# Second product of a pair accumulated onto the first in PSUM, in a convolution after group normalisation

### Which function is being tuned?

```python
# x: (32, 256, 64, 64) float32, weight: (256, 256, 3, 3) float32
def _gn(v, G=32, eps=1e-5):          # group normalisation over 8 channels x 64 x 64
    g = v.reshape(B_, G, C_ // G, H_, W_)
    m = jnp.mean(g, axis=(2, 3, 4), keepdims=True)
    s = jnp.var(g, axis=(2, 3, 4), keepdims=True)
    return ((g - m) / jnp.sqrt(s + eps)).reshape(v.shape)

x = x + conv3x3(_gn(x), weight)      # padding 1, computed by FFT in the reference
```

### What does the change do?

The two products of a pair now go to one bank: the first is copied out by ScalarE (`copy_first`, already scaled by 2 or 4), then the second is accumulated onto it, and ScalarE copies the bank again (`copy_sum`) as the sum. VectorE makes the difference from those two copies, in SBUF. TensorE's order within a unit becomes A first products, B first products, A second, B second. The pairs take banks 0 to 3 and the end terms banks 4 to 7, where all shared six before. The order of the lists of ScalarE and VectorE changes too: `copy_first` of A comes after the E0 and E5 copies, `minus_high` of the next B stands between the two `keep_inner`, `rows_a` stands before A's differences, and the adds to x are done by channel half. The first unit of all keeps its products apart, in two banks, and VectorE joins them.

```diff
-    PAIR_BANKS = (((0, 1), (2, 3)), ((4, 5), (0, 1)))
-    END_BANKS = ((2, 3), (4, 5))
+
+    PAIR_BANK = ((0, 1), (2, 3))
+    END_BANKS = ((4, 5), (6, 7))
+    BANKS = 8
     N_U = 10
 
...
             def copy_first(u, k, c):
-                bank = prod[:, PAIR_BANKS[k][c][0], :]
-                slot = ((x_done, 2 * u - 1) if c == 0 else (pair_read, 4 * u)) if k == A else \
-                    (pair_read, 4 * u + c + 1)
+
+                slot = (x_done, 2 * u - 1) if k == A else (pair_read, 4 * u + c - 1)
                 wait_all(act, (first_done, 4 * u + 2 * k + c + 1), slot)
-                ins = nc.scalar.activation(first[:, c, 0, :], bank, ACT.Copy, scale=unsc[:, 0, c:c + 1])
-                if k == B:
-                    ins = nc.scalar.activation(first[:, c, 1, :], bank, ACT.Copy, scale=unsc[:, 1, c:c + 1])
-                ins.then_inc(first_ready, 1)
+                nc.scalar.activation(first[:, k, c, :], prod[:, PAIR_BANK[k][c], :], ACT.Copy,
+                                     scale=unsc[:, 1 if k == A else 3, c:c + 1]).then_inc(first_ready, 1)
+
+            def copy_sum(u, k, c):
+                free = (fours_added, 2 * u + c - 1) if k == A else (rows_added, 2 * u + c + 1)
+                wait_all(act, (pair_done, 4 * u + 2 * k + c + 1), free)
+                apart = isinstance(u, int) and u == 0
+                bank = prod[:, END_BANKS[c][k] if apart else PAIR_BANK[k][c], :].rearrange(
+                    "p (t w) -> p t w", w=W)
+                nc.scalar.activation(sumdiff[:, c, :, 0, :], bank, ACT.Copy,
+                                     scale=unsc[:, 0, c:c + 1]).then_inc(sum_copied, 1)
 
             def keep_inner(u, c, summed=0):
                 b0 = END_BANKS[c][0]
                 m = prod[:, b0:b0 + 2, :].rearrange("p j (s n) -> p j s n", s=2)
                 f = kept(c)[:, :, :].rearrange("p j (s n) -> p j s n", s=2)
                 wait_all(act, (inner_done, 2 * u + c + 1), (sums_ready, summed),
-                         (pair_read, 4 * u + 3) if c == 0 else (x_done, 2 * u))
+                         (pair_read, 4 * u + 2) if c == 0 else (x_done, 2 * u))
                 nc.scalar.activation(f[:, :, 0, :], m[:, :, 1, :], ACT.Copy, scale=unsc[:, 2, c:c + 1])
                 nc.scalar.activation(f[:, :, 1, :], m[:, :, 0, :], ACT.Copy,
                                      scale=unsc[:, 0, c:c + 1]).then_inc(inner_kept, 1)
@@ -292,36 +302,41 @@
                 u = 2 * i + h
                 stats = not last
                 ahead = not (last and h == 1)
-                if h == 0 and stats:
-                    add_up(i + 1, 1 - par, 0, 0, 2 * u)
-                copy_first(u, A, 0)
                 minus_high(u, E0)
                 if h == 1 and stats:
                     root_up(i + 1)
                 high(u, E0)
                 if h == 0 and stats:
-                    add_up(i + 1, 1 - par, 0, 1, 2 * u)
-                copy_first(u, A, 1)
+                    add_up(i + 1, 1 - par, 0, 0, 2 * u)
+                copy_first(u, A, 0)
                 minus_high(u, E5)
                 if h == 1 and stats:
                     norm_edges(i + 1, 0)
                     norm_rows(i + 1, 1 - par, 0, 0)
                 high(u, E5)
+                if h == 0 and stats:
+                    add_up(i + 1, 1 - par, 0, 1, 2 * u)
+                copy_first(u, A, 1)
                 if h == 1 and stats:
                     norm_rows(i + 1, 1 - par, 0, 1)
+                copy_first(u, B, 0)
                 if h == 0 and stats:
                     add_up(i + 1, 1 - par, 1, 0, 2 * u)
-                copy_first(u, B, 0)
+                copy_first(u, B, 1)
+                copy_sum(u, A, 0)
+                if h == 0 and stats:
+                    add_up(i + 1, 1 - par, 1, 1, 2 * u)
+                copy_sum(u, A, 1)
                 if ahead:
                     minus_high(u + 1, A)
                     high(u + 1, A)
-                if h == 0 and stats:
-                    add_up(i + 1, 1 - par, 1, 1, 2 * u)
-                copy_first(u, B, 1)
+                copy_sum(u, B, 0)
+                copy_sum(u, B, 1)
                 keep_inner(u, 0)
+                if ahead:
+                    minus_high(u + 1, B)
                 keep_inner(u, 1, 4 * (i + 2) if h == 0 and stats else 0)
                 if ahead:
-                    minus_high(u + 1, B)
                     high(u + 1, B)
                 if h == 0 and stats:
                     square_up(i + 1, 1 - par, 0)
...
-            def pair(u, k, c, first_unit=False):
-                if first_unit and c == 0:
+            def point(u, k, b, c, first_unit=False):
+                if first_unit and b == 0 and c == 0:
                     pe.wait_ge(u_ready, 2 * k + 2)
                 halves = first_unit and k == A and c == 0
-                if c == 0 and not halves:
-                    wait_all(pe, (hi_ready, 4 * u + k + 1), fine_ready(u, k))
-                if k == A:
-                    free = (pair_read, 4 * u) if c == 0 else (end_read, 2 * u - 1)
-                else:
-                    free = (end_read, 2 * u) if c == 0 else (pair_read, 4 * u + 1)
-                wait_all(pe, free)
+                if b == 0:
+                    if c == 0 and not halves:
+                        wait_all(pe, (hi_ready, 4 * u + k + 1), fine_ready(u, k))
+                    wait_all(pe, (sum_copied, 4 * u + 2 * k + c - 3))
+                elif not first_unit:
+                    wait_all(pe, (first_ready, 4 * u + 2 * k + c + 1))
                 hi, lo = (v[:, k, :].rearrange("p (c t j w) -> p c t j w", c=CH, t=TILES, j=2)
                           for v in (v_hi, v_lo))
-                for b in range(2):
-                    bank = prod[:, PAIR_BANKS[k][c][b], :].rearrange("p (t w) -> p t w", w=W)
-                    n = 0
-                    taps = [(kw, ci) for kw in (1, 0, 2) for ci in range(CH)]
-                    if halves:
-                        taps = [(kw, ci) for ci in range(CH) for kw in (1, 0, 2)]
-                    for kw, ci in taps:
-                        if halves and b == 0 and kw == 1:
-                            pe.wait_ge(lo_made, ci + 1)
-                        o0, o1 = max(0, 1 - kw), W - max(0, kw - 1)
-                        col = (kw * CH + ci) * C + c * P
-                        for w, v in ((u_hi, hi), (u_hi, lo), (u_lo, hi)):
-                            ins = nc.tensor.matmul(bank[:, :, o0:o1], w[:, 2 * k + b, col:col + P],
-                                                   v[:, ci, :, b, o0 + kw - 1:o1 + kw - 1],
-                                                   start=(n == 0), stop=(n == 3 * KW * CH - 1))
-                            n += 1
-                    ins.then_inc(first_done if b == 0 else pair_done, 1)
+                apart = first_unit and b == 1
+                bank = prod[:, END_BANKS[c][k] if apart else PAIR_BANK[k][c], :].rearrange(
+                    "p (t w) -> p t w", w=W)
+                n = 0
+                taps = [(kw, ci) for kw in (1, 0, 2) for ci in range(CH)]
+                if halves:
+                    taps = [(kw, ci) for ci in range(CH) for kw in (1, 0, 2)]
+                for kw, ci in taps:
+                    if halves and b == 0 and kw == 1:
+                        pe.wait_ge(lo_made, ci + 1)
+                    o0, o1 = max(0, 1 - kw), W - max(0, kw - 1)
+                    col = (kw * CH + ci) * C + c * P
+                    for w, v in ((u_hi, hi), (u_hi, lo), (u_lo, hi)):
+                        ins = nc.tensor.matmul(bank[:, :, o0:o1], w[:, 2 * k + b, col:col + P],
+                                               v[:, ci, :, b, o0 + kw - 1:o1 + kw - 1],
+                                               start=((b == 0 or apart) and n == 0),
+                                               stop=((b == 1 or first_unit) and n == 3 * KW * CH - 1),
+                                               skip_group_check=True)
+                        n += 1
+                ins.then_inc(first_done if b == 0 else pair_done, 1)
 
...
-                    wait_all(pe, (pair_read, 4 * u + 2 + c))
+                    wait_all(pe, (sum_copied, 3 + c) if first_unit else (end_read, 2 * u + c - 1))
...
-                pair(u, A, 0, first_unit)
-                pair(u, A, 1)
-                pair(u, B, 0, first_unit)
-                pair(u, B, 1)
+
+                for k, b in ((A, 0), (A, 1), (B, 0), (B, 1)) if first_unit else ((A, 0), (B, 0), (A, 1), (B, 1)):
+                    for c in range(CH):
+                        point(u, k, b, c, first_unit)
                 inner(u, first_unit)
                 outer(u)
 
...
-            def gather_pair(u, k, c):
-                m = prod[:, PAIR_BANKS[k][c][1], :].rearrange("p (t w) -> p t w", w=W)
-                f = [first[:, c, b, :].rearrange("p (t w) -> p t w", w=W) for b in range(2)]
-                pos, neg, neg2 = (unsc[:, n, c:c + 1] for n in (0, 2, 3))
```

(82 more changed lines are left out.)

### What did one profiled run look like?

One profiled execution on the slowest core, in us unless ns is written; L12 is line 12 of the kernel. 1 busy time (PEld: TensorE's weight loads), 2 busy tenths in 40 slices (PEclk: granted clock), 3 DMA queues, 4 the chain that ended last, 5 costly groups with the idle time before them and its releaser, 6 DMA issues. The chain is left out here.

```text
span 2741.5 us, 40879 instructions
## 1 busy us (share of the span) xinstructions
PE 2679.9 (98%) x15396; PEld 1511.0 (55%) x15396; DVE 2557.5 (93%) x2607; ACT 2123.0 (77%) x1868; POOL 220.6 (8%) x266
## 2 busy tenths in 40 slices
PE   3999999999999999999999999999999999999998
PEld 2455555555555555555555555555555555555555
DVE  8999999999999999999999999999999999999997
ACT  6877787777877878787777778878778777887773
POOL 0000000000000000000000000000000000000000
PEclk7999999999999999999999999999999999999999
DMA  3665665766756757656667567566566576575653
GB/s 134 143 170 117 169 164 120 175 153 131 176 138 144 174 112 172 169 116 171 155 128 176 141 142 173 135 148 171 123 161 171 116 172 162 122 176 135 149 115 92
DMA packets 73963, 405.36 MB, mean 148 GB/s; under 512 B 8208, under 2 KB 8208, under 8 KB 40848
## 3 DMA queue, kind: packets, MB, share of 16 engines
q0 software_dynamic: 36720, 133.71, 36.6%
q1 hardware_dynamic: 37152, 270.81, 26.2%
HBM read 136.58 MB, written 134.22 MB: 99 GB/s over the span
## 5 line engine op out<-in xcount | busy, mean ns | idle before, releaser
L411 PE MATMUL prod<-v_hi,u_hi 128*128 128x504 f16 (+1 forms) x3072 | 1168.2, 380 | 27.6 <-DVE v_lo L582 24.1
L411 PE MATMUL prod<-v_lo,u_hi 128*128 128x504 f16 (+1 forms) x3072 | 1168.1, 380 | 0.0
L411 PE MATMUL prod<-v_hi,u_lo 128*128 128x504 f16 (+1 forms) x3072 | 1167.9, 380 | 0.0
L265 ACT ACTIVATE v_lo<-item 128x2048 f16<-128x2048 f32 x255 | 487.1, 1910 | 365.4 <-DVE item L557 218.3
L424 PE MATMUL prod<-v_hi,ue_hi 128*128 128x256 f16 x2048 | 559.8, 273 | 12.7 <-ACT first L288 10.2
L424 PE MATMUL prod<-v_lo,ue_hi 128*128 128x256 f16 x2048 | 559.6, 273 | 0.0
L424 PE MATMUL prod<-v_hi,ue_lo 128*128 128x256 f16 x2048 | 559.5, 273 | 0.0
L411 PEld LDWEIGHTS prod<-v_hi,u_hi 128*128 128x128 f16 x3072 | 301.0, 98 | 385.8 <-issue 25.9
L411 PEld LDWEIGHTS prod<-v_hi,u_lo 128*128 128x128 f16 x3072 | 301.1, 98 | 364.4 <-issue 2.2
L411 PEld LDWEIGHTS prod<-v_lo,u_hi 128*128 128x128 f16 x3072 | 301.1, 98 | 356.9 <-issue 1.4
L269 ACT ACTIVATE v_hi<-item 128x2048 f16<-128x2048 f32 x255 | 484.3, 1899 | 0.0
(11 more groups left out here) (101 smaller groups left out, 2323.8 us busy)
## 6 DMA issues: line engine op xcount, KB each, us to landing
xbuf<-in_x_dram SPq DMA_DIRECT2D x128, 1024.0 KB, 6.6
out_dram<-xbuf SPq DMA_DIRECT2D x128, 1024.0 KB, 4.2
v_lo<-item POOLq DMA_DIRECT2D x255, 512.0 KB, 5.9
xbuf<-in_L_conv_weight_dram SPq DMA_DIRECT2D x1, 1152.0 KB, 5.1
item<-in_L_conv_weight_dram SPq DMA_DIRECT2D x1, 1152.0 KB, 7.4
```

The lines of the kernel that those rows point to most:

```text
L265: nc.scalar.activation(v_lo[:, k, :], item[:, k % 2, :], ACT.Copy, scale=-1.0).then_inc(nhi_ready, 1)
L411: ins = nc.tensor.matmul(bank[:, :, o0:o1], w[:, 2 * k + b, col:col + P], v[:, ci, :, b, o0 + kw - 1:o1 + kw - 1], start=(n == 0), stop=(n ...
```

### How long did it take before?

| what | value |
|---|---|
| time, median of 3 runs (lowest to highest) | 2742.99 us (2741.58 to 2743.15) |
| the profiled execution's own time | 2743.33 us |
| its span | 2741.5 us |
| busy: TensorE, VectorE, ScalarE | 2679.9 us (98%), 2557.5 us (93%), 2123.0 us (77%) |
| granted TensorE clock, mean | 0.992 |
| a pair's matmul, start to start | 0.215 us; 18 of them to a product, 3.88 us |
| an end product's matmul, start to start | 0.11 us; 24 of them (2.63 us) to a channel half, inner or outer |
| first inner matmul of a unit with h = 1 | 1304.37 us; outer ones of c = 1 at 1312.2, next unit at 1314.8 |
| scalar_tensor_tensor of `gather_pair`, VectorE | 0.74 us (eight in a unit) |
| copy of one product, ScalarE | 0.67 us (six in a unit) |
| float16 copy of an item, ScalarE (`minus_high`, `high`) | 1.9 us, 1.8 start to start |
| last ScalarE normalised rows for `rows_a` of the next unit end | 1296.6 us |

### Faster or slower?

The edit cost 9.0% of the run time.

The changed kernel takes 2989.4 us (median of 5 runs, 2988.22 to 2989.91) against 2743.15 us: the ratio is 1.0898, 95% interval 1.0883 to 1.0913. That is 246 us more. It is slower, as forecast, and inside the forecast range but near its upper end; the forecast was 192 us more.

What follows compares the result with a forecast made beforehand. TensorE was taken to bound the kernel, 83 us per image. Stops of 3.6 + 3.2 us, less some overlap, made 6.4 us per image, about 192 us over some 30 images: 2743 + 192 = 2935 us, range 2840 to 3000.

Steps and rivals of the forecast that it cites:

- E0: Code item, not a run; first half: A's first copy comes behind both E0 copies (3.6), ready near 1333.1, wanted at 1330.3.
- E5: Code item, not a run; first half: the next first copy comes behind the E5 copies, ready near 1339, wanted at 1334.2.
- the matmuls are the same: On TensorE: the change alters no matmul, 480 per image in 83 us, so it can hardly gain.
- VectorE's saving and ScalarE's two more copies: Per half image: VectorE sheds four 0.74 us operations, ScalarE gains two 0.67 us copies; neither sets the end today.
- the order of work decides: New order of work: TensorE waits mid-pair for ScalarE's first copy; the second inner copy stands behind B's negated copy.
- the right chain: Second half of an image: B's rows end near 1312.8 instead of 1308.5; inner copy near 1315.8, wanted at 1312.2.
- the first half of an image where VectorE's loop turns: Every second image, first half: first copies ready near 1333.1 and 1339, wanted at 1330.3 and 1334.2; about 5 us lost.
- Where the loop does not turn: First half of the other images, without VectorE's 3.9 us gap: about 1.5 us lost, so 3.2 on average.
- the forecast's term: Second half of an image: TensorE stalls about 3.6 us, its outer products waiting for the late inner copy.
- Its sum: Whole kernel: 3.6 + 3.2, less some overlap, 6.4 us per image, about 192 us over some 30 images.
- the step that failed: TensorE's waits for late ScalarE copies, mid-pair and at outer products, were added up as the cost, 6.4 us per image.

### Why was the prediction right in its direction, and where it erred?

The main cause of the loss is the order of the three engines' lists, and not the accumulation in one bank: with the accumulation, the 8 banks and ScalarE's extra copies all kept, and only the lists reordered, the kernel took 2760.5 us instead of 2989.4, and 229 of the 246 us were gone. In that kernel TensorE finishes A's pair before B's, ScalarE copies A's products early, and VectorE adds A's products to x ahead of the next rows of A.

The largest idle time that the changed order makes is VectorE's, ahead of those rows. It has to wait there for the transfer that frees the E0 item's slot and for ScalarE's normalised rows. Before the change, the adds of A (one instruction of 4.4 us) and part of the combining filled this wait, and 17.6 us of idle time were left there in the whole kernel. After it the wait is empty, 395.3 us in all, and the adds come on top. Two runs, each with one step back from the 2760.5 us, show that either order alone is enough for a large loss: moving the rows of A ahead of the adds on VectorE gave 2976.4 us, and giving TensorE alone the changed order gave 3232.2 us. The second is not VectorE's loss only, for VectorE's adds stood at their old place in it: TensorE and ScalarE waited for each other, and 174 of its 472 us are added busy time of TensorE for the same matmuls, at a mean granted clock of 0.927 against 0.992.

The two orders hang together. In the changed order TensorE completes A's pair later than before by three products of 3.88 us for the first channel half (11.6 us) and by two for the second (7.8 us), so that A's adds have no input yet at their old place. That this is why VectorE's order had to change with TensorE's is argued from the lists. How much of the 246 us belongs to each list was not separated. Of ScalarE's order two parts were tried alone in the changed kernel: with A's first copies ahead of the E0 and E5 copies again it took 2933.1 us (56 us less), and with the two inner copies together again 2985.9 us (3.5 us less).

Point by point:

- The forecast held that the matmuls are the same and that VectorE's saving and ScalarE's two more copies would not set the end. This was right: VectorE's busy time fell by 152 us and ScalarE's rose by 76 us, and with all of this kept the reordered lists gave back 229 of the 246 us.
- It held that the order of work decides, and for the second half of an image it named the right chain: adds after the rows of A, then B's rows, then the negated copy. What it did not see is that VectorE also waits there for the transfer of E0, 356.0 us in 60 waits. How much of the loss that wait alone makes was not separated, for the normalised rows come right after it: in one such place 5.72 us of idle time were ended by the transfer and 1.18 us more by the normalised rows.
- For the first half of an image where VectorE's loop turns, it put TensorE's loss at some 5 us, in two waits for first copies. The trace has 2.84 and 2.00 us in one image and 1.19 and 2.00 us in the next such image. Where the loop does not turn it put it at 1.5 us; the trace has one of 1.60 us.
- For the second half it put TensorE's loss at 3.6 us, all of it ahead of the outer products, and the waits for first copies at nothing. In four images in a row (1400 to 1710 us) TensorE waited 0.39, 0.39, 2.07 and 2.08 us at the outer products, and 1.95, 1.95, 1.99 and 0.27 us for a first copy before that. Over the whole kernel the waits for inner copies come to 55.3 us, some 1.8 us per image, half of the forecast's term.
- Its sum, 192 us of TensorE stops, is close to the 175 us by which TensorE's idle time grew. But the step that failed is that these stops are the cost ("because TensorE now waits mid-pair for ScalarE's first copy"). With that wait taken away (the second product of each pair in a bank of its own, and the first one missing from the sums) the kernel took 2989.16 us, and with the inner copy put back ahead of the negated copy of B 2985.87 us, against 2989.4. In each case other waits took over: 125.2 + 54.5 us ahead of the end products in the one run, 182.3 us ahead of the pair products in the other. The lateness of single copies against TensorE's unbroken stream cannot be added up to the time, once VectorE and ScalarE, waiting for each other, need longer for an image than the stream does. The measured period is 91.4 us per image against 83 us of matmuls, 8.4 us where the forecast had 6.4. How long these two engines need for an image was never worked out from single rows, only measured; that the forecast's sum of stops came out within 54 us of the result is in part luck.
- The busy time of TensorE grew by 71 us, which the forecast left out. The mean granted clock went from 0.992 to 0.974, and at each stop a whole record of 0.38 us is counted, where in the stream the next one starts after 0.215 us. It sets nothing in this kernel: the chain that ended last has TensorE with 3%, and the run with the mid-pair wait taken away had a clock of 0.973 and the same time.

What is left open is the last 17.6 us of the reordered kernel against before (2760.5 against 2742.9). TensorE's idle time is 13 us above that of before, of which 12.3 us are waits for the first copies.

The Trainium skill, in "Perfetto Trace Analysis", section "Identifying the Most-Contended Engine", says that "The most-contended engine is the one with highest occupancy", to be optimised first, and that TensorE is to be judged by other measures than its matmul busy time, the busy share of its weight loads among them. Read so, the trace of the changed kernel puts VectorE first: 81% busy, against 74% for ScalarE and 51% for TensorE's weight loads, while its matmuls have 92%. The runs agree as to the engine: taking 121.5 us of TensorE's waits away changed nothing, and moving one call on VectorE was worth 216 us. But it was the place of the work in VectorE's list that counted and not its amount, which had fallen by 152 us in the slower kernel. The same page, section "Matmul Optimizations", advises using all 8 PSUM banks. No run here shows a gain from it: the kernel with 6 banks took 2743 us, the best one with 8, which differs in more than the banks, 2760.5 us.

### What carries over to other kernels?

When several engines work through fixed lists, ask for each list what an engine does while it must wait, and whether a change moves work out of that place; such a wait, left empty twice per image at some 6 us each, came to 395 us of VectorE's idle time here, while 152 us of saved VectorE time gave nothing. Follow the loop of waits once around, and compare its length with the busiest engine's stream, before adding up that engine's stops. When stops are taken away and come back elsewhere with about the same total, and the time stays, the engine only follows.

### What did the runs show of the hardware that was not expected?

A short idle time of TensorE is not always followed by the same clock. In the run where the second product of each pair went to a bank of its own, so that TensorE never waited in mid-pair, it stood for 1.96 us ahead of its inner products at 1467.29 us, after an unbroken stream, and the windows view then has (the granted clock is the number before the DMA share):

```profile
1461.00:1464.00 3.00, 3.00 (x16) 1.37 (x14) 2.97 (x3) 3.00 (x4) 0.00 (x0) 1.00 0.00 0
...
1467.00:1469.00 2.00, 1.71 (x13) 1.41 (x14) 2.00 (x1) 0.82 (x2) 0.00 (x0) 0.82 1.08 143
1469.00:1471.00 2.00, 2.00 (x11) 1.38 (x10) 1.97 (x1) 0.00 (x0) 0.00 (x0) 0.50 0.65 86
1471.00:1473.00 2.00, 2.00 (x17) 1.63 (x15) 2.00 (x2) 1.26 (x2) 0.00 (x0) 0.82 0.00 0
```

The clock was at 0.50 (1.2 GHz) about a microsecond after the stream had begun again, and back at full speed some 3 us later. The changed kernel shows both cases within 50 us: a stop of 1.95 us, ended at 1407.05, was followed by a granted clock of 0.53 from 1408 to 1410 us and 0.62 in the 2 us after that, while two stops of 2.84 and 2.00 us, ended at 1450.02 and 1456.09, were followed by 1.00 (2.4 GHz) throughout. What made the difference is not shown.

VectorE's idle time where its loop turns was 3.3 us in the stretch of the changed kernel, 3.9 us before and up to 5.5 us in the reordered kernel that took 2760.5 us, each put down to nothing that the profile shows.
